# Graph layer kernel: untested register loads, support products ahead of placements, and all rankings before the first gather

### What is the reference?

```
xn = layernorm(x)                                   # x: 3125 nodes x 256
support = xn @ W                                    # 256 x 256
msgs = support[dst] * edge_weight[:, None]          # 53125 edges
gnn  = segment_sum(msgs, src, 3125)
x = x + gnn + linear_attention(xn)                  # q softmax over features, k softmax over nodes, 8 heads
x = x + moe(layernorm(x))                           # 8 experts, top 2, hidden 682
```

### What does the change do?

The register loads of the turns lose the test that each value lies in 0 to 24. All 13 pairs of support products are issued on TensorE before any edge is placed, with the counts of group 1 among them; three batches of the first group are prepared meanwhile, in a ring of three instead of two. Groups 1, 2 and 3 are then each ranked in one piece on VectorE, after batches 2, 5 and 8 of the first group's eleven, in the form that groups 0 and 1 had (base added and planes summed on VectorE); ScalarE's `lift` and the five-part rankings in the turns are gone.

```diff
--- before.py
+++ after.py
@@ -45,9 +45,12 @@
     RG = 2 * GU
     KB, KE, KH = 4, 8, 6
     LAG = 6
-    KR = (16, 14, 14, 14)
+    EARLY_PAID = (6, 9, 12)
+    RANK_1 = (11, 13)
+    RANK_AFTER = (None, None, 3, 6)
+    KR = (24, 14, 14, 14)
+    EARLY_RING = KH * KB // KE
     KTURNS = (None, (TO[0], TO[1] - 2), (TO[1], TO[2] - 2), (TO[2], TO[3] - 3))
-    RANK_AT = (None, None, tuple(range(2, 12, 2)), tuple(range(TO[1] + 1, TO[2] - 2, 3)))
     A_K, A_V = TO[2] - 1, TO[3] - 2
     BANKS = ((0, 1, 3, 4, 5), (0, 1, 3, 4), (0, 1, 2))
     NBLK = (2 * N + XP * (L - 1)) // L
@@ -58,7 +61,7 @@
     PAIRS = -(-T // 2)
     HALF = 12
     assert sum(GC) == C and P * T == N and P * C == E and T % GB == 0 and T % 2 and NBLK % 4 == 0
-    assert 2 * KE <= KH * KB and all(n % GU == 0 for n in GN) and 2 * NMAX <= 512
+    assert EARLY_RING * KE <= KR[0] and all(n % GU == 0 for n in GN) and 2 * NMAX <= 512
 
     def group_of(u):
         return max(g for g in range(NG) if TO[g] <= u)
@@ -110,7 +113,6 @@
         i = 2 * (u - first) + (k - 1) // 4
         return i if k in (1, 5) and 0 <= i < PAIRS else None
 
-    assert all(len(RANK_AT[g]) == 5 for g in range(2, NG)) and RANK_AT[3][-1] < A_K
     assert max(len(mixed_in(u)) for u in range(TURNS)) <= 3 and sum(len(mixed_in(u)) for u in range(TURNS)) == PAIRS
 
     ctx = ExitStack()
@@ -169,11 +171,11 @@
         eq_chunks = carve(KH * KB * NMAX, P)
 
         def eq_row(b):
-            at = b % 2 * KE if b < EARLY else (b - EARLY) % KH * KB
+            at = b % EARLY_RING * KE if b < EARLY else (b - EARLY) % KH * KB
             return eq_rows[:, at:at + batches[b].n, :]
 
         def eq_chunk(b):
-            at = b % 2 * KE if b < EARLY else (b - EARLY) % KH * KB
+            at = b % EARLY_RING * KE if b < EARLY else (b - EARLY) % KH * KB
             n, N_g = batches[b].n, GN[batches[b].g]
             return eq_chunks[:, at * NMAX:at * NMAX + n * N_g].rearrange("p (k n) -> p k n", n=N_g)
 
@@ -326,7 +328,6 @@
         counted = sem("counted")
         base_ready = sem("base_ready")
         base_made = sem("base_made")
-        lifted = sem("lifted")
         roots_loaded = sem("roots_loaded")
         map_made = sem("map_made")
         map_psum = sem("map_psum")
@@ -670,13 +671,6 @@
                         act.activation(payload[:, (2 * k + 1) * N_g:(2 * k + 2) * N_g], hot, ACT.Copy,
                                        scale=wgt[:, c:c + 1]).then_inc(weight_paid, 1)
 
-            def lift(g):
-
-                act.wait_ge(base_made, g + 1)
-                for t in range(T):
-                    of_tile = by_tile(running, g)[:, t, :]
-                    act.activation(of_tile, of_tile, ACT.Identity, bias=tile_base[:, t:t + 1]).then_inc(lifted, 1)
-
             def weigh_rows(n0, n1):
                 u = n0 // GU
                 act.wait_ge(decoded, group_of(u) + 1)
@@ -697,15 +691,17 @@
             act.wait_ge(var_ready, 1)
             act.activation(rstd, rstd, ACT.Sqrt).then_inc(std_ready, 1)
             act.wait_ge(stats_ready, 1)
-            for i in range(max(PAIRS + 2, EARLY)):
+            for i in range(PAIRS + 2):
                 if i < PAIRS:
                     normalise(i)
                 if 1 <= i <= PAIRS:
                     copy_T(i - 1)
-                if 2 <= i < PAIRS + 2:
+                if i >= 2:
                     copy_support(i - 2)
-                if i < EARLY:
-                    pay(i)
+                if i in EARLY_PAID:
+                    pay(EARLY_PAID.index(i))
+            for b in range(len(EARLY_PAID), EARLY):
+                pay(b)
             weigh_rows(0, GU)
 
 
@@ -760,9 +756,6 @@
                         copy_q(pair_at(u, k, A_Q))
                     if (n - u * GU) // 2 < len(mixed_in(u)):
                         copy_qT(mixed_in(u)[(n - u * GU) // 2])
-                for g in range(2, NG):
-                    if u == RANK_AT[g][2]:
-                        lift(g)
                 if A_K <= u < A_K + PAIRS:
                     copy_k(u - A_K)
                 for r in q_shifted_in(u):
@@ -889,20 +882,25 @@
             pe.wait_ge(numbers_in_psum, 1)
             count_up(0)
             pe.wait_ge(s_w, 16)
-            for i in range(max(PAIRS + 1, EARLY + 1)):
+            for i in range(PAIRS + 1):
                 if i < PAIRS:
                     transpose_x(i)
-                if 1 <= i <= PAIRS:
+                if i >= 1:
                     support(i - 1)
-                if 1 <= i <= EARLY:
-                    for j in range(batches[i - 1].n):
-                        place(i - 1, j)
                 if i == 1:
                     turn_map(0)
-                if i == 6:
+                if i == RANK_1[0]:
                     count_up(1)
-                if i == 9:
+                if i == RANK_1[1]:
                     turn_map(1)
+            for b in range(EARLY):
+                for j in range(batches[b].n):
+                    place(b, j)
+                for g in range(2, NG):
+                    if b == RANK_AFTER[g]:
+                        count_up(g)
+                    if b == RANK_AFTER[g] + 1:
+                        turn_map(g)
             pe.wait_ge(s_w2, 80)
             for c in range(DC):
                 mm = pe.matmul(ps[:, 1, 0:XP], ones[:], wr_sb[:, c, :], start=(c == 0), stop=(c == DC - 1))
@@ -995,11 +993,6 @@
                     for b in batches_at(n - LAG - 1):
                         for j in range(batches[b].n // 2, batches[b].n):
                             place(b, j)
-                    for g in range(2, NG):
-                        if n == RANK_AT[g][1] * GU + 4:
-                            count_up(g)
-                        if n == RANK_AT[g][2] * GU + 4:
-                            turn_map(g)
                     if k == 3 and A_K <= u < A_K + PAIRS:
                         project_k(u - A_K)
                     if u == A_KMAX + 1 and k == 1:
@@ -1200,8 +1193,7 @@
                 steps.mark(v.tensor_scalar(tile_base[:, 0:1], first_slot[:, 0:1], -1.0, None, ALU.add))
                 steps.link(v.scalar_tensor_tensor(tile_base[:, 1:T], first_slot[:, 1:T], -1.0, ends[:, 0:T - 1],
                                                   ALU.add, ALU.subtract))
-                if g < 2:
-                    steps.link(v.tensor_copy(base_ps, tile_base))
+                steps.link(v.tensor_copy(base_ps, tile_base))
                 dve.sem_inc(base_made, 1)
                 steps.mark(v.tensor_scalar(reached, blocks_to, lane, 0.0, ALU.is_le, ALU.add,
                                            accum_out=chunk_map[:, 0:1]))
@@ -1211,18 +1203,11 @@
                 dve.sem_inc(map_made, 1)
 
             def rank_select(g):
-
-                if g < 2:
-                    steps.link(v.tensor_tensor(by_tile(running, g), by_tile(running, g), over_columns(base_ps, g), ALU.add))
-                else:
-                    dve.wait_ge(lifted, T * (g - 1))
+                steps.link(v.tensor_tensor(by_tile(running, g), by_tile(running, g), over_columns(base_ps, g), ALU.add))
                 steps.link(v.tensor_tensor(by_tile(running, g), by_tile(running, g), by_tile(in_tile, g), ALU.mult))
 
             def rank_reduce(g):
                 into = slot[:, GO[g]:GO[g + 1]]
-                if g >= 2:
-                    steps.link(v.tensor_reduce(into, by_tile(running, g).rearrange("p t c -> p c t"), AX.X, ALU.add))
-                    return
                 n = GC[g]
                 for planes in (12, 6, 3):
                     low, high = running[:, 0:planes * n], running[:, planes * n:2 * planes * n]
@@ -1314,7 +1299,7 @@
 
                 g, first_col, n, _ = batches[b]
                 cols, N_g = slice(first_col, first_col + n), GN[g]
-                ring = 2 if b < EARLY else KH
+                ring = EARLY_RING if b < EARLY else KH
                 if b >= ring:
                     free = batches[b - ring] if b < EARLY or b >= EARLY + ring else batches[EARLY - 1]
                     dve.wait_ge(edges_placed, free.first + free.n)
@@ -1336,20 +1321,16 @@
                 columns_hot(b)
                 if b == 0:
                     take_map(0)
-                if b == 2:
-                    rank_mask(1)
-                if b == 3:
-                    rank_scan(1)
-                    rank_count(1)
-                if b == 5:
-                    rank_base(1)
-                if b == 6:
-                    rank_select(1)
-                if b == 7:
-                    rank_reduce(1)
-                    rank_slot(1)
-                if b == 9:
-                    take_map(1)
+                for g in range(1, NG):
+                    if b == (None, EARLY_RING - 1, RANK_AFTER[2] + 2, RANK_AFTER[3] + 2)[g]:
+                        rank_mask(g)
+                        rank_scan(g)
+                        rank_count(g)
+                        rank_base(g)
+                        rank_select(g)
```

(21 more changed lines are left out.)

### Where does the old version spend its time?

The page is one execution under the profiler, slowest core; times in us unless marked ns, Lnnn a source line. Parts: engine busy times, 40 slices in busy tenths (PEclk is TensorE's granted clock), DMA queues, the critical chain, the costliest instruction groups (busy, mean ns, idle before and its releaser), DMA issues.

```text
span 1492.3 us, 19915 instructions
## 1 busy us (share of the span) xinstructions
PE 1175.4 (79%) x4902; PEld 902.3 (60%) x4903; DVE 760.8 (51%) x1416; ACT 569.4 (38%) x1634; POOL 679.6 (46%) x774
## 2 busy tenths in 40 slices
PE   0667867775776788977976766657999999999996
PEld 0556655554554566755754544655777777777775
DVE  7564677767667676675446664863222222122221
ACT  0445668545766476774323322111112111111121
POOL 0001776476675676666765344033333333433332
PEclk9988888978899999998988978558999999999998
DMA  5012332432336232335372434540212212112121
GB/s 142 1 35 72 105 105 83 59 106 86 88 93 81 85 107 87 92 84 88 105 263 72 139 104 61 177 171 15 36 29 34 34 29 35 32 32 35 30 33 21
DMA packets 46805, 115.18 MB, mean 77 GB/s; under 512 B 11588, under 2 KB 20152, under 8 KB 46603
## 3 DMA queue, kind: packets, MB, share of 16 engines
q0 software_dynamic: 35328, 81.83, 24.2%
q1 hardware_dynamic: 10690, 30.73, 6.1%
q10 hardware_dynamic: 710, 1.75, 0.5%
HBM read 97.20 MB, written 17.07 MB: 77 GB/s over the span
## 4 chain that ended last, share of the span: by engine, by line
PE 52%; DVE 25%; issue 12%; DVEq 6%; DMA 2%; POOL 2%; ACT 1%; POOLq 0%; SPq 0%; ACTq 0%
PE ps L1106 17%; PE ps L1121 10%; DVE state L1519 9%; PE ps L919 7%; PE ps L884 6%; DVEq L1439 5%; DVE arena L1324 4%; PE ps L1114 2%; PE ps L925 2%; DVE arena L1188 2%; PE ps L868 1%; PE ps L1068 1%; PE ps L982 1%; DVE arena L1322 1%; PE ps L1098 1%
## 5 line engine op out<-in xcount | busy, mean ns | idle before, releaser
L565 POOL DMA_INDIRECT state<-support_table,work x512 | 489.7, 957 | 429.3 <-PE ps L919 156.1
L919 PE MATMUL ps<-state 128*125 128x256 f32 x1024 | 333.2, 433 | 139.5 <-DVE state L1519 122.1
L919 PEld LDWEIGHTS ps<-state 128*125 128x125 f32 x1024 | 200.2, 211 | 230.3 <-issue 149.8
L1519 DVE TENSOR_TENSOR state<-state,ps 125x256 f32 x512 | 213.6, 417 | 159.8 <-PE ps L919 71.9
L1106 PE MATMUL ps<-arena,work 128*128 x896 | 269.5, 454 | 1.0 <-ACT work L627 0.7
L884 PE MATMUL ps<-arena 125*128 125x272 f32 (+3 forms) x850 | 247.0, 416 | 2.4 <-DVE arena L1324 2.4
L667 ACT ACTIVATE arena<-arena 125x136 f32<-125x136 f32 (+3 forms) x425 | 159.6, 392 | 222.2 <-DVE arena L1324 221.7
L686 ACT ACTIVATE state<-state,work 128x125 f32<-128x125 f32 x512 | 163.5, 386 | 159.9 <-DVE state L1376 159.9
L1106 PEld LDWEIGHTS ps<-arena,work 128*128 128x128 f32 x896 | 166.7, 191 | 79.5 <-issue 3.9
L884 PEld LDWEIGHTS ps<-arena 125*128 125x128 f32 x850 | 176.0, 210 | 35.8 <-DVE arena L1322 2.8
L1618 DVE TENSOR_TENSOR work<-ps,work 128x682 f32<-128x682 f32 x56 | 48.6, 868 | 284.3 <-ACT work L803 284.3
(11 more groups left out here) (210 smaller groups left out, 1007.1 us busy)
## 6 DMA issues: line engine op xcount, KB each, us to landing
arena<-in_w_up SPq DMA_DIRECT2D x32, 341.0 KB, 7.3
state<-support_table,work POOLq DMA_INDIRECT x512, 2.8
arena<-in_w_down SPq DMA_DIRECT2D x16, 384.0 KB, 8.6
support_table<-state SPq DMA_DIRECT2D x5, 560.0 KB
x_out<-state SPq DMA_DIRECT2D x1, 2800.0 KB
norm_table<-state SPq DMA_DIRECT2D x5, 560.0 KB
state<-in_x SPq DMA_DIRECT2D x3, 560.0 KB
state<-in_x ACTq DMA_DIRECT2D x2, 560.0 KB
```

Source lines behind the costliest of these rows:

```text
L565: pool.indirect_dma_start(out=gbuf[:, n % RG, :], out_offset=None, in_=support_table, in_offset=bass.IndirectOffsetOnAxis(ap=gidx[:, n:n + ...
L919: pe.matmul(slot_ps(n), onehot[:, n % RG, :], gbuf[:, n % RG, :], start=True, stop=True)\
L1519: v.tensor_tensor(a, a, slot_ps(n), ALU.add).then_inc(chunk_added, 1)
```

### How long did it take before?

| what | value |
|---|---|
| median of three runs | 1489.75 us |
| profiled execution: own time / span | 1494.06 / 1492.3 us |
| first gather starts | 141.91 us |
| last turn's register load | 929.5 us |
| PE, DVE, ACT, POOL busy | 1175.4, 760.8, 569.4, 679.6 us |
| indirect gather on POOL, 512 of them | 957 ns each, idle before them 429.3 us |
| starts of gathers that wait for nothing | 298.58, 299.84, 301.09 us: 1.25 us apart |
| chain that ended last, by engine | PE 52%, DVE 25%, issue 12%, DVEq 6% |
| granted TensorE clock, whole span | 0.899 |

### What was predicted before the run?

VectorE was taken to set the gather stage's pace, with GpSimd's 10.0 us per turn as floor. From 1490 us, 92 us saved there and 24 us added before the gathers gave 1422 us; predicted 1421 us, range 1400 to 1446.

### Did it help?

New time over old: 0.9263, so faster.

The changed kernel takes 1380.99 us (1380.19 to 1381.29), the kernel before 1490.07 us in the same comparison: ratio 0.9263, 95% interval 0.9247 to 0.9279, that is 109 us faster. The forecast was 1421 us, with 1400 to 1446 as its range: the direction was right and the size short by 40 us.

What follows compares the result with a forecast made beforehand.

Steps and rivals of the forecast that it cites:

- The step that failed: Gather stage, turns from 29 on: TensorE-bound turns give 14 us, turns 44 to 52 2 us, the last twelve 15 us.
- VectorE and its queue set the turns: Gather stage: VectorE sets the pace, as GpSimd issued gathers 1.49 us apart where it needs 1.25 us when nothing holds it.
- A turn's eight tests: Gather stage, between two additions: eight range tests of 183 + 23 ns, 1.65 us in each of 64 turns, 105 us of queue.
- The turns up to 29: Gather stage up to chunk 232: turns of about 12 us fall to 10.2, giving 33 us to chunk 96, then 28 us.
- The turns from 29 to 44: Gather stage: TensorE is busy 152 of 180 us from 480 to 660 us, so only 14 us were counted.
- The turns from 44 to 52: Gather stage: these turns already run at 10.1 us, near GpSimd's floor of 10.0 us, so they give 2 us.
- The last twelve turns: End of the gather stage: bound by VectorE and its queue, they give 15 us.
- The first stage grows by 24 us: Before the gathers: two rankings join VectorE's chain, which ends near 165 us instead of 140, so gathers begin 24 us later.
- The rankings take 46 us off VectorE: Gather stage: rankings of groups 2 and 3, some 23 us each, leave it; with the tests 151 us off VectorE.
- The risk named: Whole kernel: TensorE and waits set the turns, gathers give back some 20 us, first stage grows 30, 1500 us; slower: 0.03.

### Why was the prediction right in direction and wrong in size?

**The main cause of the 109 us is the range tests of the register loads.** With them alone left out the kernel took 1368.98 us, 120 us less than the 1490 us of before. The rest of the change is a loss beside that: put together with the tests left out it takes 1380.99 us, 12 us more. By itself, with the tests put back into the changed kernel, it was a gain of 32 us (1457.52 us). With the tests out, that rest has two parts of opposite sign. Support products first, with the larger ring and group 1 ranked in one piece, give 34 us (1368.98 to 1334.91 us, when the rankings of groups 2 and 3 stay in the turns); moving those two rankings ahead of the first gather costs 46 us (1334.91 to 1380.99 us).

**The step that failed is what the turns from 29 on give back.** The prediction counted 14 + 2 + 15 = 31 us there, and they gave 65 us; the first stage and the turns up to 29 add 10 us to the shortfall. With the tests alone left out these turns gave the same 65 us, and with the tests alone put back into the changed kernel they gave nothing (-2 us), so the missing time is the tests'. It was lost in the sum twice: a turn's tests were counted at 1.65 us and are 2.2, and TensorE's load and GpSimd's pace were taken for limits that they were not yet.

- **VectorE and its queue set the turns.** Right. Leaving out 141 us of its queue gave 120 us, and leaving out half of the tests gave 69 us (1422.22 us).
- **A turn's eight tests cost 8 x (183 + 23) ns = 1.65 us.** This term was mis-sized. It summed the durations of the records, but the chain of waits shows them 0.28 us apart, 2.2 us per turn, and the gap between two turns fell from 2.65 to 0.43 us. That makes 141 us of queue instead of 105, 36 us more. It was readable before: 15 of the 64 turns have 2.64 or 2.65 us of idle, put down to no wait, ahead of an addition in the timeline of the kernel before.
- **The turns up to 29 fall to about GpSimd's 10.0 us.** Right: 64.5 us came back there where 61 had been counted. GpSimd started the first 465 gathers 1.25 us apart without a break. But either removal alone comes near the floor there: leaving out the tests alone gave 58.3 us, and taking the rankings out with the tests still in gave 53.6.
- **The turns from 29 to 44 are near TensorE's limit, since it is busy 152 of 180 us.** Wrong. They gave 27.4 us instead of 14. TensorE was busy 149.9 of their 176.6 us before and 142.1 of their 149.2 us afterwards, with nearly the same number of matmuls (582 and 591). So its idle time gave 19.5 us, and its busy time, taken as fixed, gave 7.8 us as its granted clock rose from 0.92 to 0.96. Only now is it near a limit, and so is GpSimd with 15 turns of 10.0 us. The Trainium skill, in "Trainium Architecture — The Big Picture", in the section on the inside of one NeuronCore, says that the engines run their own streams in parallel and meet only at semaphores; here the trace agrees in that TensorE's idle time in the gather stage fell from 199 to 108 us when VectorE's work and gaps became shorter.
- **The turns from 44 to 52 already run at GpSimd's pace and give 2 us.** Wrong. They gave 9.8 us. Their 10.1 us only happened to equal GpSimd's 10.0 us. The additions of the kernel before lagged some 21 us behind the gathers there (the gather of chunk 408 at 736.8 us, the mask made in that turn at 757.9 us, both shown below), with data landing 2.8 us after its issue, so they were not waiting for GpSimd. In the changed kernel seven of these eight turns took 8.7 to 9.3 us.
- **The last twelve turns give 15 us.** Too small: 27.9 us, and 27.5 us with the tests alone left out. Twelve turns of tests are 12 x 2.2 = 26 us of queue, so they count about in full there. TensorE's idle time in these turns fell from 56.8 to 38.9 us and its busy time from 124.8 to 114.8 us, at a granted clock of 0.83 and then 0.93; how much of the gain is the clock alone is not shown.
- **The first stage grows by 24 us.** It grew by 17.6 us. TensorE reached the counts of group 1 at 63 us and not at 75; most pairs of support products came 2.16 us apart there, at a granted clock of 1.00. VectorE's idle wait for the counts was 5.1 us. The two rankings cost nearly what was counted: 24.8 and 26.2 us for 24 and 25. VectorE's last edge columns ended at 151.5 us, not near 165, but then it waited 5.9 us for TensorE to place the last edges, a wait that was not in the sum.
- **The rankings take 46 us off VectorE in the gather stage, beside the tests' 105.** These two don't add in time: with the tests in, taking the rankings out of the turns shortens the stage by 51.8 us (797.6 to 745.8); with the tests out, by 6.1 us (674.2 to 668.1). Before, they cost partly through 32.7 us in which GpSimd waited at two groups' borders; with the tests alone left out 1.2 us of that remained. The prediction held the sum of both at GpSimd's 10.0 us and did not ask what either removal would give alone; so it did not see that the rankings' 51 us ahead of the gathers buy 6 to 8 us behind them.
- **The risk named, that TensorE and the waits between engines set the turns and the time ends at 1500 us,** did not come about: with the tests put back into the changed kernel it took 1457.52 us, still below before.

The lag of the kernel before in the turns from 44 to 52, first GpSimd's timeline, then VectorE's (start, duration, idle before):

```profile
736.83 0.94 POOL L565 DMA_INDIRECT state<-support_table,work  x1 [0.30 <-issue]
```

```profile
757.87 1.20 DVE L1376 TENSOR_TENSOR state<-ps,work 128x1000 f32<-128x1000 f32 x1
```

The rows that bear out the first stage, VectorE's timeline in the changed kernel (start, duration, idle before); they show the wait of group 1 for its counts, the start of ranking 2, its wait for its counts, the first edge columns after it, and the wait for the last placements:

```profile
63.61 0.18 DVE L1235 TENSOR_SCALAR small<-ps 128x25 f32<-128x25 f32 x1 [5.13 <-PE ps L831]
...
86.47 3.12 DVE L1176 TENSOR_TENSOR arena<-arena,ps 125x2850 f16<-125x2850 f32 x1
...
97.40 0.18 DVE L1235 TENSOR_SCALAR small<-ps 128x25 f32<-128x25 f32 x1 [1.19 <-PE ps L831]
...
111.29 1.23 DVE L1307 TENSOR_TENSOR arena<-ps,arena 125x1024 f32<-125x1024 f32 x1
...
157.44 0.24 DVE L1336 SCALAR_TENSOR_TENSOR small<-ps,small 128x8 f32<-128x8 f32 x2 [5.91 <-PE ps L906]
```

### What carries over to other kernels?

Cost a run of register instructions by the step from one start to the next, or by the engine's idle gap around it, and not by the sum of their durations. When two consumers of the same slack are removed at once, ask which one alone reaches the next bound: here, with the tests out, taking the rankings out of the turns saved 6 to 8 us there and delayed the first gather by 54 us, so work that a ring of buffers can bridge is better left in the loop than moved into a stage that must end before the ring starts. A rate that equals another engine's rate proves no dependence; look at the lag between producer and consumer first.

### What did the runs show of the hardware?

- A range test of one register on VectorE is two records, 183 and 23 ns, in a step of 0.28 us; in the eight steps, 2.2 us, no other instruction started on the engine.
- A load of eight registers (596 ns) without tests left a gap of only 0.43 us between two additions in the turn shown, as most of it ran beside the addition before (load from 724.1 us, addition from 724.06 to 724.48 us in the same place of the kernel before); with the tests the gap was 2.65 us. A load of four took 341 ns. The Trainium skill, in "DMA: Bandwidth & Descriptors", in the section on latency and other measured facts, gives some 600 ns as the floor of such a load: the eight agree, the four do not, and the measurement decides.
- TensorE's granted clock over the gather stage rose from 0.87 to 0.94 of full speed when the gaps in its work became shorter (idle 199 us, then 108 us), and the mean record of the 128x256 chunk product fell from 433 to 414 ns.
